# Folding the softmax row sums of both heads onto 64 rows and summing them in two f32r products

## The chip, the cores and the metric

The kernel runs on 8 cores of one Trainium2 chip. The metric is the device time of the slowest core, in microseconds. Each core has its own TensorE (matrix products), VectorE, ScalarE and GpSimd, and queues that issue DMAs (SyncE's, above all). All eight cores run the same program on their share of the batch, four elements each, with no communication.

## The reference

One cross-attention layer and one gated feed-forward network, on `x` (32, 112, 256) with a context (32, 375, 256), all in float32:

```python
x = x + xattn(layernorm(x), ctx)
x = x + ffn(layernorm(x))
# xattn: 16 heads of 64
q = (layernorm(latents) * w + b) @ Wq
k, v = split((layernorm(context) * w + b) @ Wkv)
attn = clip(q @ k.T * 64 ** -0.5, -11, 11)
attn = softmax(attn)                    # over the 375 keys
out = (attn @ v) @ Wo + bo
# ffn, ternary weights with a scale per output
h = silu(x @ w1 * s1) * (x @ w2 * s2)
h = gelu(h @ h1 * t1); h = gelu(h @ h2 * t2)
out = h @ w3 * s3
```

## The kernel before

Each core has E = 4 batch elements. The 16 heads of an element are 8 pairs, and a pair g (0 to 31 over the core) has its two heads on rows 0 to 63 and 64 to 127 of a tile. Keys run over three chunks of 128 (375 in all, padded). Large products are kept exact by splitting each operand in a high and a low part of type f32r: `in_three` (L592) issues high·high, high·low and low·high. The row sums, scores and values of the attention are plain float32 products, each of which appears as two records in the trace.

After a prologue (context and latent normalisation, first keys, values and queries), the attention runs in eight groups t = 0 to 7 of four pairs (`group`, L770). TensorE does in group t, in this order: the row sums of group t − 1 (`sum_rows`, unit S), its values product (`pv`, unit P), the scores of the four pairs of t (`qk`), the projections of V (units called V1 to V3 here), those of four keys (units K1 to K4 here; in group 0 the two units of pairs 6 and 7, called K6 and K7), in group 0 also the queries Q4 to Q7, then in some groups an output projection (`project_o`), transposes of the next context (X) or of rows for the network (T). The last two pairs of group 7 are summed apart (`last_dens`), so its S has two pairs only. After group 7 comes the drain: sums and values of the last group, the output projection, the last normalisation; then the network.

The order on every engine is written out by hand, and each engine runs its list strictly in order; semaphores join them. Units S, P, K, V and Q outside the prologue share a ring of two PSUM banks (`RING`), so a unit can start only when the unit two places ahead has been emptied: K, V and Q by a copy on ScalarE (`empty_k` L944, `empty_v` L948, `empty_q` L953), S by VectorE's reciprocal (L1198), P by VectorE's `norm_o` (L1207).

VectorE in group t: reciprocal of S and `norm_o` for t − 1; in groups 1, 3 and 5 the split of a new context (`split_ctx`); for the four pairs the clip of the exponentials (L1180); then `sum_chunks` (L1183) for each, which adds the three key chunks of both heads into one of four buffers `sums` of 128 rows by 2 heads by 112 queries (L1190, L1193); the low part of O (`tail_of_o`, L1212); then, by group, the normalisation of a context (in 0, 2 and 4), splits of weights, statistics, the normalisation of rows (`normalise_rows`, groups 3, 5 and 7), and `finish`. ScalarE in group t: the four exponentials (L993), the high part of O (L960), the copies of V, the copies of K, in group 0 also a cast of VH and, by turns, copies of Q and casts of Wo, and in later groups "looks" at the network's weights (L982).

The row sums (L685): for each pair and head one product with a matrix of ones of 64 columns sums over 128 rows and repeats the sum on the 64 rows of its head. SyncE's queue copies the network's weights to an internal DRAM tensor and loads them; GpSimd sets constants and copies `smalls` (L562), which the first context normalisation needs.

Of the kernel before, what the change touches and what calls it, by code (L numbers as in the profile page):

```python
# [281 lines left out]
def program(nc, io, out):  # L282
    ff_copy = nc.dram_tensor("ff_copy", [P, FF_COLS], F32, kind="Internal").ap()
    with ExitStack() as ctx:
# [40 lines left out]
        keys = sb("keys", [P, PAIRS, SKP])  # L325
        ctx_in += [sb("ctx_in%d" % n, [SP_, SC, DIM]) for n in (1, 2)]
        sums = sb("sums", [SP_, SUMS, 2, NQ])
        rden = sb("rden", [P, GROUP * NQ])
        oT = sb("oT", [P, GROUP * NQ])
        bo_rows = sb("bo_rows", [P, DIM])  # L330
        xT_hi = sb("xT_hi", [P, KC, ROWS], F32R)
        xT_lo = sb("xT_lo", [P, KC, ROWS], F32R)
        seen = sb("seen", [P, LOOK // 2])
        k_end = place["next"] = max(place["next"], k_at + 4 * ROWS * (2 * HC + 4))
        q_full_at = place["next"]
        q_full = sb("q_full", [P, PAIRS, ROWS])
# [22 lines left out]
        work = sb("newton_work", [P, E, 3])  # L359
        x_work = sb("x_work", [P, E, 3])  # L360
        ones = sb("ones", [P, D])
        low_parts = sb("low_parts", [P, EARLY_LOOKS + LATE_LOOKS])
        low_seen = sb("low_seen", [P, 2])
        idle = sb("idle", [1, 1])
# [43 lines left out]
        tails = {n: sem("tail_" + n) for n in KV_COLS}  # L408
        wq_heads, wq_cuts = ([sem("%s%d" % (name, n)) for n in range(QUADS)] for name in ("wq_head", "wq_cut"))
        wo_heads, wo_cut = sem("wo_heads"), sem("wo_cut")  # L410
        set_up, ident_set, zeros_set = sem("set_up"), sem("ident_set"), sem("zeros_set")
        ctx_loaded, x_loaded = [sem("ctx_loaded%d" % e) for e in range(E)], sem("x_loaded")
        chunk_loaded = [sem("chunk_loaded%d" % c) for c in range(SC)]
        stats_done, mv_ready, rstd_ready, ctx_normed = sem("stats_done"), sem("mv_ready"), sem("rstd_ready"), sem("ctx_normed")
# [5 lines left out]
        head_done, x_head, x_split = sem("head_done"), sem("x_head"), sem("x_split")  # L420
        scores_ready, exp_done, clipped = sem("scores_ready"), sem("exp_done"), sem("clipped")
        half_summed, chunks_summed = sem("half_summed"), sem("chunks_summed")
        rden_ready, o_normed = sem("rden_ready"), sem("o_normed")
        o_head, o_split = sem("o_head"), sem("o_split")
        last_den, last_pv, last_rden = sem("last_den"), sem("last_pv"), sem("last_rden")
# [34 lines left out]
        with nc.Block() as block:  # L460
# [77 lines left out]
            @block.gpsimd  # L538
            def _(pool):
                roots_done = {"n": 0}  # L540

                def roots(out, mean_var, n, ready, at_least, done):
                    pool.wait_ge(ready, at_least)
                    inverse_root(nc, pool, out[:], mean_var[:, :, 1:2], [const[:, 0:n, k:k + 1] for k in range(3)],
                                 [work[:, 0:n, k:k + 1] for k in range(3)], newton, NEWTON_OPS * roots_done["n"], done)
                    roots_done["n"] += 1

                def ctx_roots(e):
                    roots(rstd, mv, SC, mv_ready, SC * (e + 1), rstd_ready)

                nc.gpsimd.memset(ident[:], 0.0).then_inc(ident_set, 1)
                pool.wait_ge(ident_set, 1)
                nc.gpsimd.affine_select(out=ident[:], in_=ident[:], compare_op=ALU.not_equal, fill=1.0,
                                        base=0, pattern=[[-1, P]], channel_multiplier=1).then_inc(ident_set, 1)
                for k, c in enumerate((EPS, -0.5, 1.5)):
                    nc.gpsimd.memset(const[:, :, k:k + 1], c).then_inc(set_up, 1)
                nc.gpsimd.memset(keys[:, :, SK:SKP], 0.0).then_inc(zeros_set, 1)
                nc.gpsimd.memset(ones[:], 1.0).then_inc(set_up, 1)
                pool.wait_ge(zeros_set, 1)
                pool.wait_ge(set_up, 4 + 2)  # L560
                pool.wait_ge(kv_in["K0"], 16)
                nc.gpsimd.tensor_copy(smalls[:], raw_first[:, FIRST_COLS:]).then_inc(smalls_in, 1)  # L562
                for t in range(GROUPS):
                    if t in NORM_AT and NORM_AT[t] not in VECTOR_ROOTS:
                        ctx_roots(NORM_AT[t])
                        pool.wait_ge(rstd_ready, NORM_AT[t])
                    if t == 1:
                        pool.wait_ge(bo_in, 16)
                        pool.wait_ge(x_normed, E)
                        for e in range(E):  # L570
                            nc.gpsimd.tensor_tensor(x[:, e, :], x[:, e, :], bo_rows[0:NQ, :], ALU.add).then_inc(x_biased, 1)
                        pool.wait_ge(x_biased, E)

            @block.tensor
            def _(pe):
# [109 lines left out]
                def sum_rows(t):  # L685

                    ps = open_unit(("S", t))
                    for n, g in enumerate(SUMMED_OF[t]):
                        pe.wait_ge(chunks_summed, g + 1)
                        for h in range(2):  # L690
                            last = nc.tensor.matmul(ps[h * D:(h + 1) * D, n * NQ:(n + 1) * NQ], ones[0:SP_, :],  # L691
                                                    sums[:, g % SUMS, h, :], start=True, stop=True)
                    last.then_inc(unit_ready, 1)

                def pv(t):
# [206 lines left out]
                for m in range(2, GROUP):  # L902
                    project_q(m)
                pe.wait_ge(set_up, 6)
                for t in range(GROUPS):
                    group(t)

# [20 lines left out]
            def _(act):  # L928
# [34 lines left out]
                def last_head_of_o(n):  # L963
                    act.wait_ge(last_normed, n + 1)
                    nc.scalar.copy(oT_hi[:, PAIRS - 2 + n, :], oT[:, (LAST_PAIRS + n) * NQ:(LAST_PAIRS + n + 1) * NQ]).then_inc(last_head, 1)

                def head_of_wo(n):
                    m = slice(2 * n, 2 * n + 2)
# [74 lines left out]
                for t in range(GROUPS):  # L1043
                    if t and turns(t - 1):
                        empty_ctx(turns(t - 1)[0])
                    if t in LOOKS_BEFORE:
                        look_early(LOOKS_BEFORE[t])
                    for g in PAIRS_OF[t]:
                        exp(g)
                    if t:  # L1050
                        head_of_o(t - 1)
                    for unit in values_of(t):
                        empty_v(*unit)
                    for unit in keys_of(t):
                        empty_k(*unit)
                    if t == 0:
                        head("VH")
                        act.wait_ge(wo_in, 16)
                    for n, m in enumerate(queries_of(t)):
                        empty_q(m)  # L1060
                        head_of_wo(n)
                    if t in ROWS_AT and t % 2:
                        empty_rows(ROWS_AT[t])
                    if t in LOOKS_BEHIND:
                        look_early(LOOKS_BEHIND[t])
                    if t in ROWS_AT and t % 2 == 0:
                        empty_rows(ROWS_AT[t])
# [38 lines left out]
            def _(dve):  # L1106
# [76 lines left out]
                def sum_chunks(g):  # L1183

                    dve.wait_ge(clipped, g + 1)
                    if g >= SUMS:

                        wait_ready(dve, ("S", group_of(g - SUMS)))
                    p, total = probs[:, g % PROBS], sums[:, g % SUMS]
                    nc.vector.tensor_tensor(total, p[:, :, 0, :], p[:, :, 1, :], ALU.add).then_inc(half_summed, 1)  # L1190
                    dve.wait_ge(half_summed, g + 1)
                    some = slice(0, KEYS_IN[2])
                    nc.vector.tensor_tensor(total[some], total[some], p[some, :, 2, :], ALU.add).then_inc(chunks_summed, 1)  # L1193

                def reciprocal_of_sums(t):
                    cols = slice(0, len(SUMMED_OF[t]) * NQ)
# [138 lines left out]
                for t in range(GROUPS):  # L1335
                    if t and rows_of(t - 1):
                        tail_rows(rows_of(t - 1)[0])
                    if t:
                        reciprocal_of_sums(t - 1)
                        norm_o(t - 1)  # L1340
                        for e in turns(t - 1):
                            split_ctx(e)
                    if t == GROUPS - 1:
                        look_for_low_bits(0)
                    for g in PAIRS_OF[t]:
                        if g == FINAL[1]:
                            set_inexact(0)
                        clip(g)
                    for g in SUMMED_OF[t]:
                        sum_chunks(g)  # L1350
                    if t:
                        tail_of_o(t - 1)
                    if t in NORM_AT:
                        normalise_ctx(NORM_AT[t])
                    if t == 0:
                        tail("VH")
                    if t == 1:
                        for half in range(2):
                            cut_wo(half)
                    if t + 1 in NORM_AT:  # L1360
                        ctx_stats(NORM_AT[t + 1])
                    if t % 2 and t > 1:
                        normalise_rows(t // 2 - 1)
                    for e in output_of(t):
                        finish(e)
# [104 lines left out]
```

## Time and profile before

| | us |
|---|---|
| Median of 3 runs | 232.79 (232.69 to 233.11) |
| Span of the profiled execution (slowest core, core 0) | 230.3 |
| Spans of the eight cores | 227.8 to 230.3 |
| TensorE busy | 222.9 (97%) |
| VectorE busy | 158.4 (69%) |
| ScalarE busy | 110.2 (48%) |
| GpSimd busy | 10.9 (5%) |
| Share of TensorE in the chain that ended last | 91% |
| Share of VectorE in it | 6% |

The span runs from the first to the last instruction of the core; the time of a run holds what lies around it as well, 2.5 us by the median. In the rows, L1198 is line 1198 of the kernel. A busy TensorE includes the fill and drain of its pipeline: a product is listed with its whole latency while the next starts inside it, so starts of neighbours, not durations, tell what a product costs.

### The profile page before, as it was taken

How to read it: one execution, taken by the hardware profiler on the slowest of the kernel's cores; microseconds unless marked ns; L12 is line 12 of the kernel's file. 1: busy time of each engine (PE TensorE's matmuls, PEld its weight loads, DVE VectorE, ACT ScalarE, POOL GpSimd, SP SyncE). 2: the span in 40 equal slices, each digit the busy share in tenths (PEclk: the TensorE clock that was granted, in tenths of full speed). 3: DMA queues.
4: the chain of work that ended last, by engine and by line, in shares of the span. 5: the costliest groups of instructions: out<-in, count | busy, mean ns of one | idle time of the engine just before them, and what ended most of it. 6: DMA issues, size and time to landing. Idle time of an engine off the chain costs nothing.

```text
span 230.3 us, 5482 instructions; the slowest of 8 cores (227.8 to 230.3 us)
## 1 busy us (share of the span) xinstructions
PE 222.9 (97%) x2270; PEld 205.4 (89%) x2270; DVE 158.4 (69%) x359; ACT 110.2 (48%) x197; POOL 10.9 (5%) x46
## 2 busy tenths in 40 slices
PE   7999999999999999999999999999999999999990
PEld 7888899899899898998998997999999989999990
DVE  3999688998907998539978089957999731333242
ACT  2568686643524626487496686129551121212200
POOL 1000600005000050000000000000000000000000
PEclk9999999999999999999999999999999999999998
DMA  6999876766746787766767100999000000000002
GB/s 129 248 352 284 255 158 160 143 144 142 139 108 210 231 230 242 202 212 141 167 141 165 66 3 4 269 276 336 37 0 0 0 3 0 0 0 0 3 21 64
DMA packets 13098, 30.42 MB, mean 132 GB/s; under 512 B 1424, under 2 KB 2960, under 8 KB 12816
## 3 DMA queue, kind: packets, MB, share of 16 engines
q1 hardware_dynamic: 12672, 29.68, 47.9%
q8 instruction: 20, 0.33, 0.6%
q10 hardware_dynamic: 400, 0.36, 0.5%
q14 instruction: 6, 0.05, 0.1%
HBM read 29.58 MB, written 11.99 MB: 181 GB/s over the span
## 4 chain that ended last, share of the span: by engine, by line
PE 91%; DVE 6%; issue 1%; ACT 0%; POOL 0%; POOLq 0%; DVEq 0%; ACTq 0%
PE banks L595 35%; PE banks L802 28%; PE banks L679 9%; PE banks L704 8%; PE banks L868 3%; PE banks L691 3%; PE banks L579 3%; PE banks L603 1%; DVE wkv_lo L1301 1%; DVE x_n L1173 1%; DVE x_stats L1161 1%; PE banks L723 1%; PE banks L714 1%; PE banks L746 0%; DVE ctxT_lo L1155 0%
## 5 line engine op out<-in xcount | busy, mean ns | idle before, releaser
L1098 ACT ACTIVATE full<-banks,smalls 128x448 f32<-128x448 f32 x16 | 9.9, 635 | 39.3 <-PE banks L802 39.3
L993 ACT ACTIVATE probs<-banks 128x672 f32<-128x672 f32 x32 | 20.9, 736 | 14.2 <-PE banks L679 14.1
L1198 DVE RECIPROCAL rden<-banks 128x448 f32<-128x448 f32 (+1 forms) x8 | 22.3, 2782 | 3.2 <-PE banks L691 3.2
L802 PE MATMUL banks<-b_lo,h 128*128 128x448 f32 x64 | 23.4, 365 | 0.0
L802 PE MATMUL banks<-b_hi,h 128*128 128x448 f32 x64 | 23.4, 365 | 0.0
L802 PE MATMUL banks<-a_hi,ff_early 128*128 128x448 f32 x64 | 23.3, 364 | 0.0
L802 PE MATMUL banks<-a_lo,ff_early 128*128 128x448 f32 x64 | 23.2, 362 | 0.0
L946 ACT COPY keys<-banks 128x375 f32<-128x375 f32 x32 | 15.0, 472 | 15.5 <-PE banks L595 15.5
L679 PE MATMUL banks<-q_full,keys 64*64 64x112 f32 x768 | 21.3, 260 | 0.0
L950 ACT COPY v<-banks 128x512 f32<-128x512 f32 x24 | 14.1, 588 | 13.7 <-PE banks L595 13.7
L679 PEld LDWEIGHTS banks<-q_full,keys 64*64 64x64 f32 x768 | 18.9, 133 | 2.0 <-issue 0.6
L595 PE MATMUL banks<-ctxT_hi,wkv_hi 128*128 128x376 f32 x60 | 20.4, 340 | 0.1
L595 PE MATMUL banks<-ctxT_hi,wkv_lo 128*128 128x376 f32 x60 | 20.1, 335 | 0.0
L595 PE MATMUL banks<-ctxT_lo,wkv_hi 128*128 128x376 f32 x60 | 20.1, 335 | 0.0
L595 PE MATMUL banks<-wkv_hi,ctxT_hi 128*128 128x512 f32 x48 | 19.5, 407 | 0.0
L595 PE MATMUL banks<-wkv_lo,ctxT_hi 128*128 128x512 f32 x48 | 18.7, 390 | 0.0
L704 PE MATMUL banks<-probs,v 128*64 128x112 f32 x360 | 18.7, 259 | 0.0
L595 PE MATMUL banks<-wkv_hi,ctxT_lo 128*128 128x512 f32 x48 | 18.7, 390 | 0.0
L1180 DVE TENSOR_SCALAR probs<-probs 128x672 f32<-128x672 f32 x32 | 15.5, 508 | 4.2 <-ACT probs L993 2.8
L704 PEld LDWEIGHTS banks<-probs,v 128*64 128x64 f32 x360 | 17.7, 136 | 0.0
L1409 DVE CAST a_hi<-full 128x448 fp32r<-128x448 f32 x8 | 3.1, 394 | 17.6 <-ACT full L1098 17.6
L1245 DVE TENSOR_TENSOR x<-banks,x 112x256 f32<-112x256 f32 x4 | 1.7, 424 | 18.4 <-PE banks L595 18.4
(166 smaller groups left out, 491.9 us busy)
## 6 DMA issues: line engine op xcount, KB each, us to landing
ff_copy<-in_ff_dram SPq DMA_DIRECT2D x44, 256.0 KB, 5.3
ff_early<-ff_copy SPq DMA_DIRECT2D x12, 512.0 KB, 4.7
h<-ff_copy SPq DMA_DIRECT2D x8, 512.0 KB, 9.5
ctx_in<-in_ctx_dram SPq DMA_DIRECT2D x3, 384.0 KB, 14.0
raw_q<-in_wq_dram SPq DMA_DIRECT2D x4, 256.0 KB, 9.6
raw_o<-in_wo_dram SPq DMA_DIRECT2D x1, 1024.0 KB, 13.6
w<-ff_copy SPq DMA_DIRECT2D x1, 1024.0 KB, 15.7
raw_kv_K<-in_wkv_K_dram SPq DMA_DIRECT2D x3, 256.0 KB, 9.5
```

The source lines that it names most:

```text
L579: nc.tensor.matmul(banks[:, 7, 0:P], ident[:], ident[:], start=True, stop=True)
L595: last = nc.tensor.matmul(out, a, b, start=start and n == 0, stop=stop and n == len(passes) - 1)
L679: last = nc.tensor.matmul(banks[first:first + HALF, slot_bank(g, h), c * NQ:(c + 1) * NQ], keys[rows, m, c * SP_ + first:c * SP_ + first + ...
L691: last = nc.tensor.matmul(ps[h * D:(h + 1) * D, n * NQ:(n + 1) * NQ], ones[0:SP_, :], sums[:, g % SUMS, h, :], start=True, stop=True)
L704: last = nc.tensor.matmul(ps[h * D:(h + 1) * D, n * NQ:(n + 1) * NQ], v[0:KEYS_IN[c], c, 2 * (g % PAIRS) + h, :], probs[0:KEYS_IN[c], g % ...
L802: made = nc.tensor.matmul(ps[:, cols], w_of(w[:, k, m * P:(m + 1) * P]), x_of(part[i][:, k, cols]), start=first and i == 0, stop=last and ...
L946: nc.scalar.copy(keys[:, m, 0:SK], bank(("K", e, m))[:, 0:SK]).then_inc(act_emptied, 1)
L950: nc.scalar.copy(v[:, c, 8 * half:8 * half + 8, :], bank(("V", e, half, c))[0:SP_, :].rearrange("p (h d) -> p h d", d=D)).then_inc(act_emp ...
L993: nc.scalar.activation(probs[:, g % PROBS].rearrange("p h c n -> p h (c n)"), banks[0:SP_, first:first + 2, 0:SC * NQ], ACT.Exp).then_inc( ...
L1098: nc.scalar.activation(full[:, m % 2, :], bank((name, m))[:, 0:ROWS], ACT.Gelu, scale=s[:, m:m + 1]).then_inc(act_emptied, 1)
L1180: nc.vector.tensor_scalar(p, p, float(np.exp(-CLIP)), float(np.exp(CLIP)), ALU.max, ALU.min).then_inc(clipped, 1)
L1198: nc.vector.reciprocal(rden[:, cols], bank(("S", t))[:, cols]).then_inc(rden_ready, 1)
```

## The change

Between VectorE's `sum_chunks` and TensorE's `sum_rows` three steps are put in. `fold_sums` on VectorE adds rows 64 to 127 of the four pairs' sums to rows 0 to 63, once per head; head 0 lands on rows 0 to 63 and head 1 on rows 64 to 127 of one tile `folded` of 448 columns. `head_of_fold` on ScalarE casts it to the f32r tile `folded_hi`. `tail_of_fold` on VectorE subtracts that and leaves `folded_lo`. `sum_rows` then multiplies both parts by `blocks_r`, a 128x128 matrix with two 64x64 blocks of ones, built once on GpSimd. The row sums of the last two pairs (`last_dens`) stay as they are.

In the orders: the folds stand behind the group's `sum_chunks`, the subtraction behind `tail_of_o`; the cast stands in ScalarE's list behind the first copy of K in the group, and in group 7, which has none, behind the copies of V. `sum_chunks` waits for the fold of the group before (VectorE's own work) where it waited for S. Some tiles move: `rden` shares the place of `oT`, `seen` that of `xT`, `folded_lo` that of `folded`.

```diff
-        rden = sb("rden", [P, GROUP * NQ])
+        (folded_lo,), _ = over(place["next"], ("folded_lo", [P, GROUP, NQ], F32R))
+        (blocks,), _ = over(place["next"], ("blocks", [P, P], F32))
+        folded = sb("folded", [P, GROUP, NQ])
+        folded_hi = sb("folded_hi", [P, GROUP, NQ], F32R)
         oT = sb("oT", [P, GROUP * NQ])
+        rden = oT
...
+                nc.gpsimd.memset(blocks[:], 0.0).then_inc(blocks_set, 1)
+                pool.wait_ge(blocks_set, 1)
+                for h in range(2):
+                    part = slice(h * D, (h + 1) * D)
+                    nc.gpsimd.memset(blocks[part, part], 1.0).then_inc(blocks_set, 1)
+                pool.wait_ge(blocks_set, 3)
+                nc.gpsimd.tensor_copy(blocks_r[:], blocks[:]).then_inc(blocks_set, 1)
...
                 def sum_rows(t):
                     ps = open_unit(("S", t))
-                    for n, g in enumerate(SUMMED_OF[t]):
-                        pe.wait_ge(chunks_summed, g + 1)
-                        for h in range(2):
-                            last = nc.tensor.matmul(ps[h * D:(h + 1) * D, n * NQ:(n + 1) * NQ], ones[0:SP_, :],
-                                                    sums[:, g % SUMS, h, :], start=True, stop=True)
+                    pairs = len(SUMMED_OF[t])
+                    pe.wait_ge(fold_cut, t + 1)
+                    for n, part in enumerate((folded_hi, folded_lo)):
+                        last = nc.tensor.matmul(ps[:, 0:pairs * NQ], blocks_r[:], part[:, 0:pairs, :].rearrange("p g n -> p (g n)"),
+                                                start=n == 0, stop=n == 1)
                     last.then_inc(unit_ready, 1)
...
+                def head_of_fold(t):
+                    pairs = len(SUMMED_OF[t])
+                    act.wait_ge(halves_folded, 2 * t + 2)
+                    nc.scalar.copy(folded_hi[:, 0:pairs], folded[:, 0:pairs]).then_inc(fold_headed, 1)
...
-                    for unit in keys_of(t):
+                    for n, unit in enumerate(keys_of(t)):
                         empty_k(*unit)
+                        if n == 0:
+                            head_of_fold(t)
+                    if t == GROUPS - 1:
+                        head_of_fold(t)
...
                     if g >= SUMS:
-
-                        wait_ready(dve, ("S", group_of(g - SUMS)))
+                        dve.wait_ge(halves_folded, 2 * group_of(g))
...
+                def fold_sums(t):
+                    pairs = len(SUMMED_OF[t])
+                    dve.wait_ge(chunks_summed, GROUP * t + pairs)
+                    for h in range(2):
+                        part = slice(h * HALF, (h + 1) * HALF)
+                        nc.vector.tensor_tensor(folded[part, 0:pairs, :], sums[0:HALF, 0:pairs, h, :], sums[HALF:SP_, 0:pairs, h, :],
+                                                ALU.add).then_inc(halves_folded, 1)
+
+                def tail_of_fold(t):
+                    pairs = len(SUMMED_OF[t])
+                    dve.wait_ge(fold_headed, t + 1)
+                    nc.vector.tensor_tensor(folded_lo[:, 0:pairs], folded[:, 0:pairs], folded_hi[:, 0:pairs], ALU.subtract).then_inc(fold_cut, 1)
...
                     for g in SUMMED_OF[t]:
                         sum_chunks(g)
+                    fold_sums(t)
                     if t:
                         tail_of_o(t - 1)
+                    tail_of_fold(t)
```

## Rows read from the trace of the kernel before

**Rows 1.** Chain that ended last, core 0: start us, us, what.
```profile
1.52 6.34 PE banks L579 x32
...
36.36 0.65 PE banks L603 x6
37.01 0.92 PE banks L691 x16
...
57.19 11.30 PE banks L595 x66
...
143.13 0.53 PE banks L691 x8
```

**Rows 2.** TensorE in order of time: start us, us, instruction.
```profile
31.39 0.36 PE L595 MATMUL banks<-xT_hi,wq_hi 128*128 128x448 f32 x1
...
32.59 0.36 PE L595 MATMUL banks<-xT_hi,wq_hi 128*128 128x448 f32 x1
...
51.33 0.99 PE L691 MATMUL banks<-sums,ones 128*64 128x112 f32 x16
52.14 1.04 PE L704 MATMUL banks<-probs,v 128*64 128x112 f32 x18
...
61.33 0.33 PE L595 MATMUL banks<-ctxT_hi,wkv_hi 128*128 128x376 f32 x1
```

**Rows 3.** ScalarE in order of time, groups 0 and 2.
```profile
30.55 0.47 ACT L946 COPY keys<-banks 128x375 f32<-128x375 f32 x1 [0.42 <-PE banks L595]
31.59 0.47 ACT L946 COPY keys<-banks 128x375 f32<-128x375 f32 x1 [0.57 <-PE banks L595]
31.95 1.05 ACT L1003 CAST wkv_hi<-raw_kv_VH 128x1024 fp32r<-128x1024 f32 x1
32.90 0.54 ACT L955 COPY q_full<-banks 128x448 f32<-128x448 f32 x1
...
63.60 0.47 ACT L946 COPY keys<-banks 128x375 f32<-128x375 f32 x1 [0.57 <-PE banks L595]
```

**Rows 4.** VectorE in order of time, groups 0 to 4.
```profile
32.77 0.38 DVE L1190 TENSOR_TENSOR sums<-probs 128x224 f32<-128x224 f32 x1
33.19 0.39 DVE L1193 TENSOR_TENSOR sums<-sums,probs 119x224 f32<-119x224 f32 x1
33.50 0.16 DVE L236 TENSOR_SCALAR newton_work<-mv 128x3 f32<-128x3 f32 x1
...
36.27 1.22 DVE L1301 TENSOR_TENSOR wkv_lo<-raw_kv_VH,wkv_hi 128x1024 fp32r<-128x1024 f32 x1
...
52.36 2.96 DVE L1198 RECIPROCAL rden<-banks 128x448 f32<-128x448 f32 x1 [0.23 <-PE banks L691]
...
61.48 0.62 DVE L1212 TENSOR_TENSOR oT_lo<-oT,oT_hi 128x448 fp32r<-128x448 f32 x1
...
84.38 2.96 DVE L1198 RECIPROCAL rden<-banks 128x448 f32<-128x448 f32 x1
```

**Rows 5.** Line L960 by itself: duration in ns, least, median and most.
```profile
L960 ACT CAST oT_hi<-oT x8: 379/587/588, 43.7 to 147.8; 128x448 fp32r<-128x448 f32 x7, 128x224 fp32r<-128x224 f32 x1
```

**Rows 6.** In order of time: GpSimd's copy of smalls, SyncE's loads.
```profile
7.64 0.37 POOL L562 COPY smalls<-raw_first 128x40 f32<-128x40 f32 x1 [5.88 <-DMA raw_first<-in_first_dram]
...
66.77 26.34 SPq L490 DMA_DIRECT2D ff_early<-ff_copy  x12
```

**Rows 7.** In order of time: all engines, end of the attention.
```profile
142.09 0.42 DVE L1250 BATCH_NORM_STATS2 x_stats<-x 112x6 f32<-112x256 f32 x1
...
143.17 0.59 ACT L950 COPY v<-banks 128x512 f32<-128x512 f32 x1 [0.77 <-PE banks L595]
...
144.56 1.55 DVE L1198 RECIPROCAL rden<-banks 128x224 f32<-128x224 f32 x1
...
148.22 0.39 DVE L1212 TENSOR_TENSOR oT_lo<-oT,oT_hi 128x224 fp32r<-128x224 f32 x1
...
148.73 0.31 PE L595 MATMUL banks<-wo_hi,oT_hi 128*112 128x256 f32 x1
```

More of the change, by code:

```diff
@@ L327, in program @@
         sums = sb("sums", [SP_, SUMS, 2, NQ])
-        rden = sb("rden", [P, GROUP * NQ])
+        (folded_lo,), _ = over(place["next"], ("folded_lo", [P, GROUP, NQ], F32R))
+        (blocks,), _ = over(place["next"], ("blocks", [P, P], F32))
+        folded = sb("folded", [P, GROUP, NQ])
+        folded_hi = sb("folded_hi", [P, GROUP, NQ], F32R)
         oT = sb("oT", [P, GROUP * NQ])
+        rden = oT
         bo_rows = sb("bo_rows", [P, DIM])
+        xT_at = place["next"]
         xT_hi = sb("xT_hi", [P, KC, ROWS], F32R)
         xT_lo = sb("xT_lo", [P, KC, ROWS], F32R)
-        seen = sb("seen", [P, LOOK // 2])
+        (seen,), _ = over(xT_at, ("seen", [P, LOOK // 2], F32))
         k_end = place["next"] = max(place["next"], k_at + 4 * ROWS * (2 * HC + 4))
@@ L361, in program @@
         ones = sb("ones", [P, D])
+        blocks_r = sb("blocks_r", [P, P], F32R)
         low_parts = sb("low_parts", [P, EARLY_LOOKS + LATE_LOOKS])
@@ L410, in program @@
         wo_heads, wo_cut = sem("wo_heads"), sem("wo_cut")
-        set_up, ident_set, zeros_set = sem("set_up"), sem("ident_set"), sem("zeros_set")
+        set_up, ident_set, zeros_set, blocks_set = (sem(n) for n in ("set_up", "ident_set", "zeros_set", "blocks_set"))
         ctx_loaded, x_loaded = [sem("ctx_loaded%d" % e) for e in range(E)], sem("x_loaded")
@@ L422, in program @@
         half_summed, chunks_summed = sem("half_summed"), sem("chunks_summed")
+        halves_folded, fold_headed, fold_cut = sem("halves_folded"), sem("fold_headed"), sem("fold_cut")
         rden_ready, o_normed = sem("rden_ready"), sem("o_normed")
@@ L904, in _ @@
                 pe.wait_ge(set_up, 6)
+                pe.wait_ge(blocks_set, 4)
                 for t in range(GROUPS):
```

## The prediction, before the change was timed

> **What bounds the kernel now.** I read the chain of waits first, then each engine in order of time around every group of the attention, then the waits of the queues. The chain lies on TensorE through all groups of the attention: each group is one piece each for row sums (L691), values (L704), scores (L679) and projections (L595), and the next group follows [rows 1]. In this stretch time won or lost on TensorE counts in full; another engine's work counts only where TensorE comes to wait for it. So I price the products that change, then look, group by group, for every wait of TensorE that longer queues on VectorE and ScalarE create.
>
> **TensorE: what the row sums save.** One S unit stands in the chain with 0.92 us; its first product starts 0.81 us before that of the values, so 0.11 us is entry [rows 1, 2]. It becomes two products of 448 columns. A product of this shape follows its forerunner after 0.20 us (six of Q4 from 31.39 to 32.59) [rows 2], so the new unit takes 0.40. The entry gap stays, now ahead of the values; where transposes stand ahead of S (five of seven groups) it is paid on both sides. Saved: two times 0.42 and five times 0.32, together 2.4 us. The last S (two pairs, 0.53) falls into a wait priced below. Bounds: 0.32 to 0.52 each, 2.2 to 3.6 us.
>
> **VectorE: what a group gains.** Three tensor_tensor per group. The nearest row is L1212, 448 elements per row and 0.62 us [rows 4]. 64 rows instead of 128 do not shorten the elements in a row, so I take 0.62 for a fold and 0.62 for the subtraction. An instruction that needs the one before starts 0.42 after it where that lasts 0.39, an independent one 0.31 after such a start (L1190, L1193) [rows 4], so 0.03 after the end against 0.08 before it. I take 0.66 from one fold's start to the next. The Trainium skill, "VectorE: DVE Perf Modes", section "Two Vector instructions with no wait between them", holds an instruction back whose inputs start in another 32-row quadrant than the last one read; by it both folds and the subtraction behind them start only when the one before has ended, which is the 0.66; by the spacing of independent rows each would cost 0.12 less, and the sum 0.4 or so. So the halves are folded 1.39 us after the point where the tail of O starts now (0.11 for the first fold's dependence, 0.66, 0.62), and VectorE's next work comes about 2.06 later than now. Bounds per fold: 0.39 (L1193, half as long) to 0.9 (half again as long as L1212).
>
> **ScalarE: one cast per group**, 0.59 us as L960 [rows 5]. It stands in the queue right behind the first copy of a key projection and waits for both folds; the remaining copies of K, which empty the two ring banks, wait behind it.
>
> **Group 0: the wait that costs most.** Its keys are units K6 and K7, their copies at 30.55 and 31.59 [rows 3]. The cast goes between them. VectorE's last L1193 of the group starts at 33.19 [rows 4]; fold 1 at 33.61, fold 2 at 34.27, done 34.89. The cast runs 34.93 to 35.51, the copy of K7 35.43 to 35.90. TensorE's unit Q5 uses K7's bank and starts at 32.59 now [rows 2]; it will start at 35.94: 3.35 us. Behind K7's copy stand the cast of VH (0.95 to the next start [rows 3]), the copy of Q4 and a cast of Wo; Q6, which needs Q4's bank, starts 0.18 later than it could. Sum 3.5 us. The normalisation of context 1, now from 33.50 to the start of the next work at 36.27 [rows 4], moves by 2.6 to about 38.9, before the transposes at 36.36 + 3.5 [rows 1]: covered. SyncE waits for Q7, but issues its loads only at 66.77 [rows 6], behind its copies, so that stays covered too. On GpSimd the new memsets and the copy of blocks stand ahead of the copy of smalls, behind which it idled 5.88 us for a DMA [rows 6]: nothing.
>
> **Groups 1 to 6.** K4, the fourth key unit, needs the bank that K2's copy empties. In group 2 the first K product starts at 61.33 [rows 2] and units follow by 1.04, so K4 starts at 64.45; K2's copy is at 63.60 to 64.07 [rows 3], 0.38 of slack. The folds there are done at 61.48 + 1.39 = 62.87, plus what VectorE came late into the group; then 0.04, the cast, and the copy. Carried through in this way the stalls of K4 are 0.14, 0.35, 0.25, 0.37 and 0.25 in groups 1 to 5, together 1.4 us. Second, VectorE carries 2.06 more into the next group: ahead of the reciprocals of S it now idles 0.23 at 52.36 and not at all at 84.38 [rows 4]. The reciprocal of 2.96 then ends 57.11 in the frame of now, while V1, which uses the S bank, would start at 57.19 [rows 1] less what S saved plus K4's 0.14, so 56.92: 0.2 us, and 0.4 in group 4; together 0.6. Before group 6 VectorE's queue is shorter, no stall; there ScalarE's looks leave 0.1. The waits for the cut of the folds by S itself: in groups 1 and 3 it is finished about 0.7 us ahead.
>
> **The last group.** It has no keys, so the cast stands behind the copy of V3, which starts at 143.17 and takes 0.59 [rows 7]. Cast (two pairs, 0.38 [rows 5]) 143.66 to 144.04, subtraction (0.39, as L1212 at 148.22) 144.08 to 144.47, S after that, 1.4 later than now [rows 1]. Worse: VectorE stands at this subtraction, and behind it stand the 2.47 us from 142.09 to 144.56 (normalising rows 2) [rows 7]. The reciprocals start at 144.42 + 2.47 = 146.89 instead of 144.56, and everything down to the tail of O (148.22) moves by 2.33. TensorE meets that tail almost exactly today: pairs 4 and 5 of the output product start at 148.73, 0.12 after it ends [rows 7]. So 2.3 us go on to the end. What this adds to the drain swallows S's own saving.
>
> **Sum.** 3.5 + 1.4 + 0.6 + 0.1 + 2.3 − 2.4 = +5.5 us. The profiled execution spans 230.3 us, 2.5 less than the median 232.79 of the runs, which counts what lies around it. What follows the attention is unchanged: 232.8 + 5.5 = 238.3 us.
>
> **Rivals.** *The clock falls in the wait of group 0.* TensorE would stand idle 3.35 us, far longer than in any place of the stretch now. What the lower level costs: 32 records of the warm-up took 6.34 us, 198 ns each, while the same shape in L603 takes 0.65 for six, 108 ns [rows 1]; so about 2.9 us lost until it was at its higher level. 241.2 us. Against it: nothing here shows how such a wait is judged, and the granted clock reads 1.00 in the warm-up as well. The Trainium skill, "TensorE: Matmul & The Clock Gate", Part 1, says that an idle stretch sets the array back to 1.2 GHz; by that rule the forecast would be this rival. 15%.
>
> *The folds are cheap or partly covered.* With 0.39 per fold the folds of group 0 end 0.5 earlier and the stalls of K4 and V1 nearly vanish: 3.0 + 0.3 + 2.3 − 2.9 (midway for the sums) = +2.7, about 235.7 to 236.5 us. For it: the cost is not of this trace; against: the time of every tensor_tensor here goes with the elements in a row (0.39 for 224, 0.62 for 448). 17%.
>
> *VectorE becomes the bound.* With 0.9 per fold, VectorE is 0.5 later per group: +0.5 in group 0, some +1.5 for K4 and V1 in five groups: 240.5 us. 6%.
>
> *Not slower:* the folds are ready ahead of the key copies, because the sums of chunks no longer wait for S, and all the casts find their input done. Then only the saving stands: 230.4 us. It decides if the folds of group 0 are done by 31.6, K7's copy, where the chunks' last sum now begins at 33.19 [rows 3, 4]; and VectorE shows no idle ahead of L1190 to be won. 3%, shared with no change. Even a free row sum (7 times 0.92) would not pay 7.9 us of stalls.
>
> **Chances.** Forecast 59%, and 15, 17, 6, 3. The range: the forecast's own bounds are 237.0 to 239.5; taking in part of the cheap folds and of the clock I give 236.0 to 241.3. A change below 0.2% can't be told from none here. Faster 0.02, same 0.01, slower 0.97.
>
> **What would show it.** In the new trace: two products at L691's place with 0.2 between their starts; an idle TensorE of about 3.3 us near 33 us, ended by ScalarE's copy of keys; ScalarE waiting there for VectorE; short waits ahead of the fourth K unit; S of the last group started by VectorE, and pairs 4 and 5 of the last output by the tail of O. Matmuls near 36 us longer than before would speak for the clock. Wrong would be: no idle near 33 us, or folds far from 0.62.

## The result: 3.2% slower, with a clock that fell

The changed kernel takes 239.96 us (median of 4, 239.29 to 241.0) where the one before took 232.74 on the same chip (4 runs, 232.4 to 233.11): ratio 1.0319, interval 1.0299 to 1.0339, or +7.2 us. The forecast was 238.3, the range 236.0 to 241.3. The profiled execution spans 237.5 us on its slowest core (core 3). Ratios and intervals, here and below, leave out executions in a second, slower state, in which the cores of one die take longer at a lower granted clock.

The page's busy times and the granted clock of TensorE over 40 slices, kernel after:

```profile
PE 224.4 (94%) x2166; PEld 203.2 (86%) x2166; DVE 171.8 (72%) x383; ACT 113.6 (48%) x205; POOL 11.9 (5%) x50
...
PEclk9999997999999999999999999999999999999998
```

The 7 in the seventh slice (35.6 to 41.6 us) is new. Who waited for whom on core 3 after (engine, line, releaser: us in total, times, longest):

```profile
PE banks L609 <- ACT keys L961: 3.2, 1, 3.2
...
ACT folded_hi L985 <- DVE folded L1223: 6.3, 6, 3.9
...
PE banks L705 <- DVE folded_lo L1229: 1.5, 1, 1.5
...
PE banks L609 <- DVE oT_lo L1248: 0.5, 1, 0.5
```

(L609 is the projections, L705 the row sums, L718 the values, L961 the copy of keys, L985 the cast of the folds, L1223 the folds, L1229 their subtraction, L1248 the tail of O.) These are waits that the forecast named: TensorE for the keys' copy once, behind it ScalarE for the folds; and in the last group S for the subtraction and the output product for the tail of O.

**Group 0.** The answer to [rows 3, 4], VectorE and ScalarE after, in order of time:

```profile
33.51 0.39 DVE L1216 TENSOR_TENSOR sums<-sums,probs 119x224 f32<-119x224 f32 x1
33.94 1.27 DVE L1223 TENSOR_TENSOR folded<-sums 64x448 f32<-64x448 f32 x2
...
35.84 0.62 DVE L1229 TENSOR_TENSOR folded_lo<-folded,folded_hi 128x448 fp32r<-128x448 f32 x1 [0.63 <-ACT folded_hi L985]
```
```profile
35.25 0.56 ACT L985 CAST folded_hi<-folded 128x448 fp32r<-128x448 f32 x1 [3.90 <-DVE folded L1223]
35.72 0.47 ACT L961 COPY keys<-banks 128x375 f32<-128x375 f32 x1
```

The folds start 0.43 after L1216's last start and take 1.27 together. The cast starts as they end, and K7's copy behind it. TensorE after, beside [rows 2]:

```profile
32.72 0.37 PE L609 MATMUL banks<-xT_hi,wq_lo 128*128 128x448 f32 x1
36.33 0.44 PE L609 MATMUL banks<-xT_hi,wq_hi 128*128 128x448 f32 x1 [3.24 <-ACT keys L961]
36.61 0.36 PE L609 MATMUL banks<-xT_lo,wq_hi 128*128 128x448 f32 x1
...
38.06 0.58 PE L609 MATMUL banks<-xT_lo,wq_hi 128*128 128x448 f32 x1
38.44 0.58 PE L609 MATMUL banks<-xT_hi,wq_lo 128*128 128x448 f32 x1
...
40.68 0.58 PE L609 MATMUL banks<-xT_hi,wq_lo 128*128 128x448 f32 x1
...
42.92 2.54 PE L718 MATMUL banks<-probs,v 128*64 128x112 f32 x48
```

After the idle 3.24 us the products first start 0.20 apart, as before it; from about 37.7 to 41.05 they start 0.37 apart and last 0.58. Windows of TensorE after, by core (stretch, us, busy with records, granted clock, mean busy share of the DMA engines, GB/s), core 1 ahead of core 3:

```profile
38.00:39.00 1.00, 1.00 (x7) 1.00 0.80 168
...
38.00:39.00 1.00, 1.00 (x4) 0.50 1.09 160
```

0.50 is the 1.2 GHz level. Over 30 to 48 us seven cores were granted 0.91 and core 1 was granted 1.00, after the same idle time of 3.24 us. It is the control within this execution: from the start of Q5 to the values it needs 5.03 us, core 3 needs 6.59, core 0 6.61, core 7 6.43. So the clock cost 1.4 to 1.6 us. By the Trainium skill, "TensorE: Matmul & The Clock Gate", Part 1, an idle stretch brings the array to 1.2 GHz: on seven cores it did (granted 0.50), and on core 1, after the same 3.24 us, it did not.

**The last group.** TensorE after, answering [rows 7]:

```profile
149.32 0.34 PE L705 MATMUL banks<-folded_hi,blocks_r 128*128 128x224 f32 x1 [1.47 <-DVE folded_lo L1229]
...
154.87 0.28 PE L609 MATMUL banks<-wo_hi,oT_lo 128*112 128x256 f32 x1
155.67 0.38 PE L609 MATMUL banks<-wo_hi,oT_hi 128*112 128x256 f32 x1 [0.53 <-DVE oT_lo L1248]
```

**All stretches.** The stretch of group t is read from the start of the values (L704 before, L718 after) of group t−1 to the start of its own; so it ends with its own S. The last column is the finish of the attention.

| | values of group 0 | groups 1 to 6 | 7 | finish |
|---|---|---|---|---|
| before, core 0 | 37.76 | 14.38, 17.76, 14.26, 17.75, 14.45, 17.31 | 10.99 | 150.36 |
| after, core 3 | 42.92 | 14.31, 17.60, 14.29, 17.82, 14.30, 17.07 | 12.60 | 157.37 |
| after, core 1 | 40.87 | 14.30, 17.62, 14.30, 17.79, 14.30, 17.07 | 12.60 | 155.33 |

Core 3 starts 0.32 later than core 0 did. Group 0 adds 4.84, groups 1 to 6 take away 0.52, the last group and its drain add 2.37: with the 0.32 this is the 7.01 between the two finishes.

### The profile page after: what moved, and what is told of

Same layout as the page of the kernel before. It is cut to its first block and busy times, and to the rows that moved or that the text cites. A ratio compares the mean times of both kernels' runs of the same rounds, so it can differ in the third digit from the quotient of the medians.

```text
span 237.5 us, 5311 instructions; the slowest of 8 cores (234.8 to 237.5 us)
## 1 busy us (share of the span) xinstructions
PE 224.4 (94%) x2166; PEld 203.2 (86%) x2166; DVE 171.8 (72%) x383; ACT 113.6 (48%) x205; POOL 11.9 (5%) x50
## 5 line engine op out<-in xcount | busy, mean ns | idle before, releaser
L1234 DVE RECIPROCAL oT<-banks 128x448 f32<-128x448 f32 (+1 forms) x8 | 22.2, 2775 | 3.9 <-PE banks L705 3.9
L609 PE MATMUL banks<-ctxT_hi,wkv_hi 128*128 128x376 f32 x60 | 20.8, 347 | 0.1
L961 ACT COPY keys<-banks 128x375 f32<-128x375 f32 x32 | 15.0, 473 | 10.7 <-PE banks L609 10.5
L609 PE MATMUL banks<-ctxT_lo,wkv_hi 128*128 128x376 f32 x60 | 20.1, 335 | 0.0
L609 PE MATMUL banks<-ctxT_hi,wkv_lo 128*128 128x376 f32 x60 | 20.1, 335 | 0.0
L718 PEld LDWEIGHTS banks<-probs,v 128*64 128x64 f32 x360 | 17.4, 136 | 2.6 <-ACT keys L961 1.4
L609 PE MATMUL banks<-wkv_hi,ctxT_hi 128*128 128x512 f32 x48 | 19.6, 407 | 0.0
L718 PE MATMUL banks<-probs,v 128*64 128x112 f32 x360 | 19.1, 261 | 0.3 <-ACT keys L961 0.2
L609 PE MATMUL banks<-wkv_hi,ctxT_lo 128*128 128x512 f32 x48 | 18.8, 391 | 0.0
L609 PE MATMUL banks<-wkv_lo,ctxT_hi 128*128 128x512 f32 x48 | 18.8, 391 | 0.0
L1204 DVE TENSOR_SCALAR probs<-probs 128x672 f32<-128x672 f32 x32 | 14.8, 505 | 2.3 <-ACT probs L1013 1.7
L816 PE MATMUL banks<-f_hi,ff_early 128*128 128x448 f32 (+2 forms) x46 | 14.0, 323 | 0.0
```

Of the source, the lines that this page charges most:

```text
L609: last = nc.tensor.matmul(out, a, b, start=start and n == 0, stop=stop and n == len(passes) - 1)
L816: made = nc.tensor.matmul(ps[:, cols], w_of(w[:, k, m * P:(m + 1) * P]), x_of(part[i][:, k, cols]), start=first and i == 0, stop=last and ...
L961: nc.scalar.copy(keys[:, m, 0:SK], bank(("K", e, m))[:, 0:SK]).then_inc(act_emptied, 1)
L1204: nc.vector.tensor_scalar(p, p, float(np.exp(-CLIP)), float(np.exp(CLIP)), ALU.max, ALU.min).then_inc(clipped, 1)
L1234: nc.vector.reciprocal(rden[:, cols], bank(("S", t))[:, cols]).then_inc(rden_ready, 1)
```

## Experiments

**1. Group 0's wait filled.** Products without a use keep TensorE busy while it would wait.

```diff
+                        if m == 5:
+                            pe.wait_ge(exp_done, 3)
+                            warm(14)
```

> The changed kernel with 14 float32 products of the 128x128 identity put into TensorE's list ahead of Q5, where it now stands idle for 3.2 us (they write a bank whose scores have been read, 0.215 us each, 3.0 us in all). Theory (the idle stretch itself brought the clock down, and that cost 1.6 to 1.7 us on the cores it fell on): no core shows a granted clock under 1.00 between 35 and 42 us, Q6 and Q7 keep 0.20 us from start to start, the time is 238.3 (239.96 less 1.65), with less scatter between runs. Rival (the slow products near 37 us come from the burst of waiting engines and transfers there, not from the idle): clock and time stay, about 240. Rival 2 (the clock costs nothing that isn't covered by the wait for the copies): the clock stays at 1.00 and the time within 0.3 of 240.

237.83 us (237.46 to 238.02), ratio 1.0226 (1.0206 to 1.0245) to a before of 232.46: +5.4 instead of +7.2. TensorE, and the page's clock:

```profile
32.85 3.29 PE L593 MATMUL banks<-ident 128*128 128x128 f32 x28
36.26 0.44 PE L609 MATMUL banks<-xT_hi,wq_hi 128*128 128x448 f32 x1
...
38.12 0.36 PE L609 MATMUL banks<-xT_hi,wq_lo 128*128 128x448 f32 x1
```
```profile
PEclk9999999999999999999999999999999999999999
```

Q5 starts where it did, 0.44 long once more, and Q6 runs at 0.20 a product. The 1.8 us that went are what the clock cost, near core 1's reading of 1.6: shown, by two routes. It was the idle time that brought the clock down, as the burst of waiting engines and transfers is still there in this run. The fill gives back none of the wait itself.

**2, 3 and 4. Old row sums in group 0, in group 7, in both.** The listed groups return to the products over `sums`; fold, cast and subtraction are left away in them.

```diff
+PLAIN = {0}        # then {7}, then {0, 7}
...
+                    if t in PLAIN:
+                        return
```

> Group 0 alone keeps the row sums of before (no fold, no cast, products with ones); groups 1 to 7 as changed. Theory (the cast between the copies of K6 and K7 holds TensorE for 3.2 us, and the clock 1.65 more): the idle near 33 us is gone, the values of group 0 start about 37.8 to 38.1, and the time is 240.0 less 5.2 plus the 0.4 that the folded S of group 0 saved: 235.1. Rival (TensorE would have waited in group 0 anyway, for the context's normalisation or the copies of Q): only part comes back, 237 or more.

> Group 7 alone keeps the row sums of before; groups 0 to 6 as changed. Theory (S waits for the cast behind V3's copy, and the normalising of rows behind VectorE's subtraction makes everything down to the tail of O late by 2.3 us): the values of the last group start 1.5 us earlier relative to V3, pairs 4 and 5 of the last output don't wait, time 240.0 less 2.4: 237.6. Rival (what S loses is covered by the slack of the output product, only the reciprocals count): 238.5 to 239.

> Groups 0 and 7 keep the row sums of before, groups 1 to 6 are as changed. Theory (in these six the saving on TensorE just outweighs the stalls: from values to values the groups took 0.07, 0.16, 0.07, 0.15 and 0.24 less and 0.03 and 0.07 more, together about 0.5 less): 232.3, 0.2% faster than the kernel before. Rival (my forecast's own terms for groups 1 to 6: stalls 2.1, saving 2.1): 232.7 to 232.9. Rival 2 (the losses at the two ends are not independent, the middle pays what the wait of group 0 hid): 233.5 or more.

| old row sums in | us | ratio | interval |
|---|---|---|---|
| group 0 | 234.92 | 1.0100 | 1.0075 to 1.0126 |
| group 7 | 237.53 | 1.0227 | 1.0201 to 1.0252 |
| both | 232.56 | 1.001 | 0.9995 to 1.0026 |

Against the same before of 232.46: +2.5, +5.1, +0.1. Group 0 so costs 4.7 (from +7.2), the last group 2.1, and the six groups between next to nothing. Version 4 was expected at 232.3, with 232.7 to 232.9 as its rival; the interval holds both, and only the trace below speaks for the first. With group 7 alone old, the wait and the fallen clock stay; its waits and its clock:

```profile
PE banks L617 <- ACT keys L977: 3.2, 1, 3.2
```
```profile
PEclk9999995999999999999999999999999999999997
```

With group 0 alone old the clock is 0.99 or above on all cores and the wait for the subtraction is there:

```profile
PE banks L721 <- DVE folded_lo L1254: 1.5, 1, 1.5
```

The two pieces add up to 6.8 of the 7.2. In experiment 3 the clock fell on all eight cores, and on cores 0, 2 and 5 it stayed at 0.50 for 6.8 us instead of 3.4, so that its 2.1 is low: between versions 2 and 4, where the clock did not fall, the last group costs 234.92 − 232.56 = 2.4. In the version with both, core 1's groups are 14.42, 17.60, 14.30, 17.81, 14.30, 17.07 and 11.06: 0.4 less in groups 1 to 6 than core 0 of the kernel before. The rest of the study asks why so little, where six row sums save up to 0.42 each.

**5. The cast behind the second copy of keys, too,** on top of 4, so that K4 no longer waits for a copy behind the cast.

```diff
-                        if n == 0:
+                        if n == 1:
                             head_of_fold(t)
```

> Groups 0 and 7 with the row sums of before, and in groups 1 to 6 the cast behind the second copy of K instead of the first. Theory (the cast in front of K2's copy is what holds the fourth key unit, 0.85 us over groups 1 to 5 with the restarts): K4 follows K3 without a gap, groups 1 to 6 take some 0.8 less, at most 0.3 given back by the later subtraction on VectorE: 231.8 to 232.1, against 232.5 for the kernel before. Rival (K4 waits for something else, or the cut then comes too late for S): 232.5 or more.

232.66 us, ratio 1.0015 (0.9988 to 1.0043), before 232.62: missed. Core 0's groups are 14.21, 17.90, 14.13, 18.09, 14.14, 17.07: the odd ones lose the gap ahead of K4 (0.1 to 0.2), groups 2 and 4 are longer by 0.3 each. What took its place, from core 0's waits:

```profile
PE banks L617 <- DVE oT L1259: 1.0, 2, 0.6
```

L617 is the projections, and these two waits stand ahead of V1 in groups 2 and 4; V1 needs the bank that VectorE's reciprocal of S (L1259) reads. A later wait in the same group picks up what the earlier one gave back: VectorE's queue, not the ring of the keys, sets those groups' length.

**6. All placed as well as I could.** Old row sums only in group 7; group 0's cast behind the copy of Q5, the normalisation of context 1 ahead of group 0's clips; elsewhere as in 5.

```diff
+                        if n == 2:
+                            head_of_fold(t)
                         empty_q(m)
...
+                    if t == 0:
+                        normalise_ctx(1)
```

> Only group 7 keeps the row sums of before. In group 0 the fold is kept, but the cast stands behind the copy of Q5 and the cast of Wo after it, and VectorE normalises context 1 ahead of the clips of group 0, where it idled 1.75 us; in groups 1 to 6 the cast stands behind the second copy of K. Theory (the loss of group 0 was the place of the cast, not the fold): no idle of TensorE near 33 us, granted clock 1.00 there, values of group 0 0.4 us earlier than before, 231.4 to 231.8. Rival (the fold itself is too late in group 0, since VectorE's sums end at 33.5 us: transposes or S wait instead): 233 or more.

232.77 us, ratio 1.0001 (0.9983 to 1.0019), where 231.4 to 231.8 was expected: the time missed, the trace did not. The long idle time near 33 us and the fallen clock are gone (values of group 0 at 37.32 on core 0), with the fold kept, so group 0's loss was one of place in the queues; the wait for the keys' copy hangs on the cast's place, and what the second move adds was not taken apart. But core 0's groups, 14.23, 17.86, 14.13, 18.10, 14.56, 17.08, give no more than 5, with the same wait (the second line is in the 14.56, which core 0 alone shows):

```profile
PE banks L617 <- DVE oT L1261: 0.9, 2, 0.6
PE banks L701 <- ACT probs L1031: 0.3, 1, 0.3
```

**7. One product instead of two.** Version 4 without the product of the low part.

```diff
-                    for n, part in enumerate((folded_hi, folded_lo)):
+                    for n, part in enumerate((folded_hi,)):
...
```

> As e4 (groups 0 and 7 with the row sums of before, cast behind the first copy of K), with the product of the low part left out in the six other groups, so that the row sums are rounded to the high part; nothing else moves. Theory (behind keys, in groups 2 and 4, the values wait for the bank that K4's copy empties, so a shorter S gains nothing there): each of the four other S gives 0.20, the two behind keys give 0, from values to values; together 0.8 us less than e4: 231.8. Rival (each product costs its 0.20 everywhere): six times 0.20, 1.2 us less: 231.4.

232.22 us, ratio 0.9982 (0.9963 to 1.0002), before 232.62: no more than a hint, as the interval overlaps version 4's. The trace tells it. Core 1's groups against version 4's: the gain is 0 in groups 1, 3 and 5, and 0.22, 0.21, 0.24 in 2, 4 and 6. TensorE at two places, behind key projections and behind transposes:

```profile
51.45 0.37 PE L721 MATMUL banks<-folded_hi,blocks_r 128*128 128x448 f32 x1
52.17 1.08 PE L734 MATMUL banks<-probs,v 128*64 128x112 f32 x17 [0.35 <-ACT keys L977]
...
69.17 0.45 PE L721 MATMUL banks<-folded_hi,blocks_r 128*128 128x448 f32 x1
69.55 0.70 PE L734 MATMUL banks<-probs,v 128*64 128x112 f32 x10
```

Behind the keys the values start 0.72 after S even when S is one product: they wait for K4's copy to leave the bank they write. The old S was long enough to hide that copy. So behind keys a faster S saves no more than the 0.18 that the copy leaves (from the end of the keys to the values: 0.90 before, 0.72 after), and there the second product is free. Behind transposes it counts in full. S of group 5, ahead of which only 0.2 us of transposes follow the keys, turned out to belong to the first kind.

**8. The first pair's scores ahead of the values** in groups 2 and 4, on top of 6, to let V1 come later.

```diff
+                        if t in (2, 4):
+                            qk(PAIRS_OF[t][0])
```

> As e6_well_placed, and in groups 2 and 4 TensorE does the scores of the group's first pair between S and the values. Theory (the values there wait some 0.3 us for K4's copy, which the scores now cover): groups 1 and 3 to the values after them 0.25 us shorter each, 0.5 less than e6. Rival (the exponentials wait for the values and come 0.64 us later, and VectorE's queue with them, so V1 or K4 wait): no gain, or up to 0.5 us more than e6.

232.79 us, ratio 0.9997 (0.998 to 1.0014): missed. Groups 14.74, 17.35, 14.66, 17.58, 14.14, 17.07. That 0.5 passes from the even groups to the odd ones says nothing, as the values, from which the stretches are read, now start behind one pair's scores; the sum tells: groups 1 to 4 take 64.33, against 64.32 in version 6. V1's wait is longer:

```profile
PE banks L617 <- DVE oT L1264: 1.2, 2, 0.8
```

**9, 10 and 11. Work taken out of VectorE's crowded groups.** The cut of Wo moves from group 1 to 2 and the normalisation of rows 0 from group 3 to 4, on top of 6 (9), of 8 (10), and of the kernel before (11).

```diff
-                    if t == 1:
+                    if t == 2:
                         for half in range(2):
                             cut_wo(half)
...
-                    if t % 2 and t > 1:
-                        normalise_rows(t // 2 - 1)
+                    if t in (4, 5, 7):
+                        normalise_rows({4: 0, 5: 1, 7: 2}[t])
```

> As e6_well_placed, with work moved off VectorE's full groups into the groups after them, where it idles: the cut of Wo from group 1 to group 2, the normalisation of rows 0 from group 3 to group 4. Theory (behind the new folds VectorE is the bound of the odd groups: V1 waits for the reciprocal in groups 2 and 4, 0.3 us each, and that is why the late cast gained nothing): V1 doesn't wait, values to values of groups 1 to 2 and 3 to 4 fall from 17.86 and 18.10 to 17.57 and 17.78, 0.6 us less than e6. Rival (V1 waits for the copy of K3 or for the exponentials): no change against e6.

> As e9_lighter, and in groups 2 and 4 the first pair's scores between S and the values, as in e8_score_first. Theory (in e8 what the scores covered came back as the wait for the reciprocal): now the two add up, 1.0 to 1.1 us less than e6 and e8 in the trace from values to values, 231.4 to 231.7. Rival (the later exponentials make up for it): as e9.

> The kernel before with only the two moves of e9 (cut of Wo to group 2, rows 0 normalised in group 4). Theory (VectorE was not the bound anywhere in it): no change, within 0.2 us of the kernel before. Rival (the moves bring time by themselves): 0.3 us or more faster.

236.73 us (1.0165), 236.58 (1.0166) and 233.05 (1.0012, 0.9997 to 1.0028), before 232.57. The first two missed by a wait that I had made myself. TensorE in 9, core 0:

```profile
68.36 0.38 PE L617 MATMUL banks<-wo_hi,oT_hi 128*112 128x256 f32 x1 [2.85 <-DVE wo_lo L1301]
```

Group 2's output product needs the cut of Wo, which now comes too late for it; the group takes 20.61. Behind this idle time, the same on all eight cores, the clock fell on cores 2, 3, 4 and 6, where the group takes 21.96 to 23.20; in 10 it fell on seven. Group 4, without that fault, takes 17.40 instead of 18.10: the part of the theory that concerns VectorE's load was right there. Version 11 has, on core 0, groups 14.40, 17.76, 14.41, 17.75, 14.45, 17.32: the kernel before gains nothing from a lighter VectorE, as there TensorE never came to wait for it.

**12. The same moves without that fault.** Version 8, Wo's cut in its place, the statistics of context 2 behind the reciprocal in group 2, rows 0 in group 4.

```diff
+                    if t == 2:
+                        ctx_stats(2)
```

> As e8_score_first (group 7 with the row sums of before, all casts moved, first scores ahead of the values in groups 2 and 4), with two pieces of VectorE's work moved out of the odd groups: the statistics of context 2 from the end of group 1 to behind the reciprocal in group 2, the normalisation of rows 0 from group 3 to group 4. The cut of Wo stays in group 1. Theory (VectorE's queue ahead of the reciprocals of groups 2 and 4 is the bound of the middle): groups 3 and 4 take 31.4 us from values to values as in e10 (32.2 in e8), groups 1 and 2 some 31.7 (32.1 in e8): 1.2 us less than e8 in the trace, 1.6 less than the kernel before; time 231.2 to 231.6 against 232.6 for the kernel before. Rival (the clips of group 2, now 1.3 us behind the statistics, hold the next group): 231.8 or more.

The times scatter widely here (the kernel before: 232.59 to 261.56 us); the ratio is 0.9986, interval 0.9923 to 1.0048: not settled by the time. The trace is clearer. On core 6 the groups are 14.75, 16.72, 14.67, 16.72, 14.16, 17.03 and 11.06, the finish at 148.84, 1.5 before that of core 0 of the kernel before. On cores 0, 4, 5 and 6 groups 1 to 6 take 94.1 to 94.4, against 95.9. The other four lose it again: core 3 in group 2 (18.21), cores 1, 2 and 7 in group 5 (16.99, 15.37, 16.00). Core 1's waits, and ScalarE there:

```profile
ACT seen L1023 <- DMA ff_early<-ff_copy: 4.0, 1, 4.0
...
PE banks L701 <- ACT probs L1034: 2.0, 1, 2.0
```
```profile
102.23 1.06 ACT L1023 ACTIVATE seen<-ff_early 128x1024 bf16<-128x1024 uint16 x1 [4.00 <-DMA ff_early<-ff_copy]
```

ScalarE's look at the weights of the feed-forward stands in its queue ahead of that group's exponentials, and the weights land when they land. In the kernel before this wait is 0.6 on core 0, 2.1 on core 6 and not among the waits of the other six; here it is 0.8 to 4.0 on six cores. It is not that the look comes earlier: without its wait it would start at 97.4 to 99.1 here, and at 97.7 to 98.5 in the kernel before. The wait also shows elsewhere: 4.3 on core 0 in version 7, and 1.0 to 2.6 on three cores in 11. Why the weights land late on some cores stays open.

## Why the prediction was right in size and missed a step

The time lies inside the range and the sign was right. The forecast's own case was 1.7 us too short, one of its steps failed, and other errors partly cancelled.

**The step that failed: the clock in group 0's wait.** The likeliest case left the clock as it was through an idle time of 3.35 us; the fall was a rival at 15%. It fell on seven of eight cores. The rival's price, 2.9, was too high. It was taken from the mean of the warm-up, 32 records at 198 ns [rows 1]; one by one, these records of core 0 start 0.21 apart until 6.80 us and 0.11 apart from there, so that the warm-up lay at the lower level for some 5.3 us, and the stretch here is 3.4 us long. Ten products (37.71 to 41.37) took 3.66 instead of 2.0, 1.7 us in all, beside the 1.6 against core 1 and the 1.8 of experiment 1. The argument against it, that the clock reads 1.00 in the warm-up too, was no evidence: the reading is 1.00 on both sides of the step at 6.8 us, where the products' own durations change. Kernel before, core 0, the warm-up between 3 and 6 us and between 7 and 7.9 us (duration in ns, least, median and most):

```profile
L579 PE MATMUL banks<-ident x16: 421/421/421, 2.8 to 6.0; 128*128 128x128 f32 x16
L579 PE MATMUL banks<-ident x8: 275/275/281, 6.8 to 7.6; 128*128 128x128 f32 x8
```

**Group 0, the wait.** Forecast 3.35 and then 0.18; the idle time is 3.24 and Q5 starts 3.42 later than before, against core 0's start, with core 3's offset of 0.32 taken off. Fold, cast and copy stand where the working put them: folds 0.62 each and 0.65 apart (0.66 forecast), 0.43 behind L1216's start, cast 0.56 (0.59). By the Trainium skill, "VectorE: DVE Perf Modes", section "Two Vector instructions with no wait between them", an instruction with an input that starts in another 32-row quadrant than the first input of the last one that read starts only when all before it have ended, and a fold's second input starts 64 rows below its first; the trace agrees, 0.65 on an instruction of 0.62 where others of 0.39 follow at 0.31. The rival of cheap folds falls with it, and so does that of dear ones. (The first one's time was also mis-added: 232.8 + 2.7 is 235.5, not 235.7 to 236.5.)

**The last group.** Forecast +2.3; 2.37 measured: S later by 1.47 (1.4 forecast), and the output product of pairs 4 and 5 ended last by the tail of O. Right, mechanism and size; experiments 2 and 4 give 2.4 between them.

**What S saves.** Forecast 5 times 0.32 and 2 times 0.42. Behind transposes it is more, 0.41 to 0.43: from the start of the transposes to the values 1.57 before, 1.15 after. Behind keys (groups 1, 3 and 5) it is 0.18, since the values then wait for K4's copy, a wait that the long S had hidden and that the working did not look for. Experiment 7 isolates it. The prediction looked for waits that longer queues on VectorE and ScalarE create, not for one on the bank that the values take over. Four times 0.42 and three times 0.18 are 2.2, and 2.4 was forecast: the total came close by luck, as the places behind transposes gave more than forecast and those behind keys less.

**K4 and V1.** Forecast 1.4 and 0.6; measured 0.85 and 0.24. The mechanism is right, the sizes were too large: the stalls of K4 are 0.10, 0.09, 0.15, 0.34 and 0.17 in groups 1 to 5 (read from the spacing of K units against 1.04, up to the end of K4), and part of each, in groups 1 and 2 all of it, is the restart of a product that waited, some 0.1 us, visible as 0.44 against 0.33 of duration:

```profile
101.38 0.33 PE L609 MATMUL banks<-ctxT_hi,wkv_lo 128*128 128x376 f32 x1
101.79 0.44 PE L609 MATMUL banks<-ctxT_hi,wkv_hi 128*128 128x376 f32 x1
```

This is TensorE after, the fourth K unit of group 4. Groups 1 to 6 together were forecast as about even and came out 0.52 shorter; the savings and stalls read here would make it 0.7.

**In sum:** clock +1.6, groups 1 to 6 −0.5, group 0's rest and the last group +0.1 together: 1.2 of the 1.7 by which the forecast was short. That the stalls of K4 and V1 were taken 0.9 too large covered part of the missing clock, which is luck. The other 0.5 lies in the slowest core's start (0.32) and in what the trace of one execution does not resolve.

Why no version wins stays partly open. Shown is that the saving on TensorE is 0.18 behind keys, that VectorE, with some 2 us more per group, then comes to hold V1, and that with this lifted (experiment 12) groups 1 to 6 are 1.5 shorter on four of eight cores. That this would show in the time is not shown; on three of the other cores ScalarE's wait for the weights of the feed-forward takes it back.

## What to carry over

Ask of a shortened piece not only what it saves but what it hid: here the wait for a copy behind the old row sums ate over half of the saving at three of seven places. A new dependent step goes into an in-order queue behind whatever frees a shared buffer, not ahead of it; that one position cost group 0 all of its 3.2 us. And an idle time of TensorE of this length (2.85 and 3.24 us here) must be priced twice, once as a wait and, with a chance, once for the slower products after it (1.4 to 1.6 us here).

## What was new about the hardware

When the clock falls after an idle time differs from core to core. On core 3, after 3.24 us of idleness, products start 0.20 apart for 1.4 us and then 0.35 to 0.37 apart, granted 0.50, until 41.3. On cores 5 and 7, after the same 3.24 us, the first product is slow at once. TensorE of core 7 in the changed kernel, and a window of it:

```profile
35.61 0.65 PE L609 MATMUL banks<-xT_hi,wq_hi 128*128 128x448 f32 x1 [3.24 <-ACT keys L961]
...
36.00:37.00 1.00, 1.00 (x4) 0.50 0.59 174
```

On the other four it falls 0.4 to 1.5 us after the restart, and on all seven the granted clock stays at 0.50 for 3.4 us. Whether it falls at all differs too: after 3.24 us on seven cores of eight here and on all eight in experiment 3, after 2.85 us on four in experiment 9 and on seven in experiment 10. In experiment 3 it fell ahead of the restart on six cores, and where it fell 0.8 to 1.2 us ahead (cores 0, 2 and 5 there, core 2 in experiment 9) it stayed down for 6.8 us instead of 3.4. Twenty-eight records of identity products, 0.11 apart, in the gap of experiment 1 kept it at 1.00 on all eight. In the warm-up the reading of the granted clock tells nothing: it is 1.00 both while the identity products start 0.21 apart and when they start 0.11 apart.

A product that TensorE had to wait for costs about 0.1 us more than the wait (0.44 long and 0.28 to the next start, at 36.33, where its neighbours are 0.36 and 0.20); what part the wait itself has in this was not isolated, as the first key product of group 0 (29.53) is 0.44 long and 0.27 ahead of the next, too, with no idle time before it. A VectorE fold that writes 64 rows takes as long as the subtraction over 128 rows (0.62 for 448 columns): fewer rows save nothing.
